# A graph-network kernel on one core: search for edge rows, late keys, order of work at stage borders

## The diff under test

1. Search: the first destination of each row of 425 edges and of the next one come as an input of their own (`row_ends`), loaded first. ScalarE, not VectorE, converts the 85 samples of each row, with a column of row offsets beside them, so that each gather needs one count product (before: two) and two VectorE instructions; each gather starts on its own result.
2. Layer-norm statistics of x are made chunk by chunk; keys(0) runs ahead of the first. Keys 1 to 4 are made at blocks 4, 10, 16 and 23 (before: 1, 2, 3, 4), and their transposes use another PSUM bank.
3. In the layers ScalarE does both sigmoids of a chunk ahead of the copy of the next sum (`aggregated`).
4. Around the decoder, `decode1` and `decode2` of the last chunks stand later in TensorE's list; ScalarE, not VectorE, makes the high halves of the first three chunks of the second input.
5. ScalarE's `projected_hi` copy of a chunk stands behind the ReLUs of the next. `turned` alternates between two banks and two buffers (aggS, rS), and the product of the check stands earlier.

```diff
...
-    NORMS = [(0, 2), (2, NC)]
+    NORMS = [(c, c + 1) for c in range(NC)]
     S0 = 64.0
     S1 = 1024.0
 
...
-        KEYS_AT = range(1, KW)
+        KEYS_AT = {4: 1, 10: 2, 16: 3, 23: 4}
+        assert all(b + 1 < k * (PW // J) for b, k in KEYS_AT.items())
         PART = {16: (0, 4), 18: (0, 5), 20: (0, 6)}
         PART.update({8 + 2 * g: (0, g) for g in range(4)})
...
                       allow_small_or_imprecise_dtypes=True).then_inc(window_starts, 1)
-            pool.memset(row_len, float(RL * NS)).then_inc(row_len_set, 1)
+            pool.iota(samp[:, NS:NS + 1], [[0, 1]], base=-RL, channel_multiplier=RL * NS,
+                      allow_small_or_imprecise_dtypes=True).then_inc(window_starts, 1)
             pool.iota(wtop_p, [[-W * PW, KW]], base=int(TOP), channel_multiplier=-W,
                       allow_small_or_imprecise_dtypes=True).then_inc(window_starts, 1)
+            pool.memset(steps, float(RL)).then_inc(steps_set, 1)
+            pool.memset(last_start, float(E - SL)).then_inc(steps_set, 1)
             pool.memset(mhalf[:, :], -0.5).then_inc(mhalf_set, 1)
             pool.memset(ident[:, :], 0.0).then_inc(ident_set, 1)
...
             pool.memset(mv[:, :, :], 1.0).then_inc(small_set, 1)
 
-            pool.wait_ge(rows_found, 1)
             for k in range(KW):
+                pool.wait_ge(rows_found, k + 1)
                 pool.indirect_dma_start(out=Gt[:, k, :, :].rearrange("p s h -> p (s h)"), out_offset=None, in_=edges[:, :],
                                         in_offset=bass.IndirectOffsetOnAxis(ap=idx[:, k:k + 1], axis=0)
                                         ).then_inc(edges_gathered[k], 16)
...
             pool.tensor_tensor(dinv[0:P, :], deg[0:P, :], mhalf[:, 0:1].to_broadcast([P, T]), ALU.pow).then_inc(roots_ready, 1)
             def low_half(c):
 
-                pool.wait_ge(input2_hi, c + 1)
+                pool.wait_ge(input2_hi_early, c + 1) if c < EARLY else pool.wait_ge(input2_hi, c + 1 - EARLY)
                 for u0, nu, k in parts(c):
                     last = pool.tensor_tensor(V16[0:k, u0:u0 + nu, 1, :], hidden2(k, u0, nu),
                                               V16[0:k, u0:u0 + nu, 0, :], ALU.subtract)
...
 
-            dve.wait_ge(samples_loaded, 32)
-            link(nc.vector.tensor_scalar(samp, samp_i[:, :, 0], -1.0, TOP, ALU.mult, ALU.add))
+            dve.wait_ge(row_ends_loaded, 16)
+            link(nc.vector.tensor_scalar(ends, ends_i, -1.0, TOP, ALU.mult, ALU.add))
             dve.wait_ge(window_starts, 1)
-            link(nc.vector.tensor_scalar(full, wtop, samp[:, NS - 1:NS], None, ALU.is_lt))
-            nc.vector.scalar_tensor_tensor(part, wtop, samp[:, 0:1], full, ALU.is_lt, ALU.subtract).then_inc(compares_ready, 1)
-            dve.wait_ge(window_starts, 3)
-            dve.wait_ge(samples_counted, 1)
-            link(nc.vector.tensor_tensor(inrow, PS[0][0:PW, 0:KW * NS].rearrange("p (k n) -> p k n", k=KW),
-                                         wtop_p.unsqueeze(2).to_broadcast([PW, KW, NS]), ALU.is_gt))
-            link(nc.vector.tensor_reduce(cnt, inrow, AX.X, ALU.add))
-            link(nc.vector.scalar_tensor_tensor(cnt, cnt, float(RL), PS[1][0:PW, 0:KW], ALU.mult, ALU.add))
-            link(nc.vector.tensor_scalar(cnt, cnt, -float(RL), 0.0, ALU.add, ALU.max))
-            nc.vector.tensor_scalar(idx, cnt, float(E - SL), None, ALU.min).then_inc(rows_found, 1)
+            for w0, w1 in ((0, PW), (PW, KW * PW)):
+                link(nc.vector.tensor_scalar(full[:, w0:w1], wtop[:, w0:w1], ends[0:GP, 1:2], None, ALU.is_lt))
+                nc.vector.scalar_tensor_tensor(part[:, w0:w1], wtop[:, w0:w1], ends[0:GP, 0:1], full[:, w0:w1],
+                                               ALU.is_lt, ALU.subtract).then_inc(compares_ready, 1)
+            dve.wait_ge(window_starts, 4)
+            dve.wait_ge(steps_set, 2)
+            for k in range(KW):
+                dve.wait_ge(samples_counted, k + 1)
+                found = PS[k][0:PW, 0:NS + 1]
+                link(nc.vector.scalar_tensor_tensor(inrow[:, k, :], found[:, 0:NS], wtop_p[:, k:k + 1], steps, ALU.is_gt, ALU.mult,
+                                                    accum_out=cnt[:, k:k + 1]))
+                nc.vector.scalar_tensor_tensor(idx[:, k:k + 1], found[:, NS:NS + 1], cnt[:, k:k + 1], last_start, ALU.add, ALU.min
+                                               ).then_inc(rows_found, 1)
 
 
             def norm_stats(t0, t1, of):
...
+            keys(0)
             first_norm(0)
-            keys(0)
-            dve.wait_ge(onehot_iotas, 2)
+            dve.wait_ge(onehot_iotas, 1)
             for b in range(NBT):
                 onehots(b)
                 if b in KEYS_AT:
-                    keys(b)
-                if b == 1:
-                    first_norm(1)
+                    keys(KEYS_AT[b])
+                if b % 2 == 0 and b // 2 + 1 < NC:
+                    first_norm(b // 2 + 1)
...
             def high_half(c):
-                if c == 0:
-                    dve.wait_ge(sum_ready, L * NC)
                 dve.wait_ge(input2_ready, CU[c][0] + CU[c][1])
...
                             added_loops(g)
-                    if l == L - 1 and c == NC - 1:
-                        for c1 in range(4):
-                            high_half(c1)
                     if 1 <= c <= NC:
                         n0, w = CH[c - 1][0] * P, width(c - 1)
...
                         nc.vector.tensor_tensor(rS[:, 0:w], PS[IB][:, 0:w], rS[:, 0:w], ALU.add).then_inc(new_input, 1)
-                    if l == L - 1 and 2 <= c < NC:
+                    if l == L - 1 and c == NC - 1:
+                        high_half(EARLY)
+                    if l == L - 1 and 2 <= c < NC - 1:
                         decoder_bias(c - 2)
                     if c >= 2 and l < L - 1:
                         n0, w = CH[c - 2][0] * P, width(c - 2)
...
                         checked_loops()
+                    if l == L - 1 and c == NC - 1:
+                        decoder_bias(c - 2)
                     if l == L - 1 and 2 <= c < NC:
                         decoded(c - 2)
                         norm_scales(c - 2)
                     if l == L - 1 and c == NC:
+                        decoder_bias(c - 2)
                         high_half(4)
-                        decoder_bias(c - 2)
                         decoded(c - 2)
                         norm_scales(c - 2)
...
-            pe.wait_ge(compares_ready, 1)
+            pe.wait_ge(window_starts, 4)
+            pe.wait_ge(samples_converted, 1)
             for k in range(KW):
-                ks = slice(k * PW, (k + 1) * PW)
-                nc.tensor.matmul(PS[0][0:PW, k * NS:(k + 1) * NS], part[:, ks], samp, start=True, stop=True)
-                last = nc.tensor.matmul(PS[1][0:PW, k:k + 1], full[:, ks], row_len, start=True, stop=True)
-            last.then_inc(samples_counted, 1)
+                pe.wait_ge(compares_ready, 1 if k == 0 else 2)
+                nc.tensor.matmul(PS[k][0:PW, 0:NS + 1], part[:, k * PW:(k + 1) * PW], samp,
+                                 start=True, stop=True).then_inc(samples_counted, 1)
 
             def transposed_keys(k):
 
                 if k == 0:
                     pe.wait_ge(ident_set, 2)
+                else:
+                    pe.wait_ge(state_encoded, (1, 4, NC, NC)[k - 1])
+                if k == KW - 1:
+                    pe.wait_ge(comb_copied, L)
                 pe.wait_ge(keys_ready, k + 1)
-                if k >= 1:
-                    pe.wait_ge(keys_copied, k)
                 for h, v in enumerate((pf, kf)):
-                    last = nc.tensor.transpose(PS[KEYB][0:SL, h * PW:(h + 1) * PW], v[:, k, :], ident[0:PW, 0:PW])
+                    last = nc.tensor.transpose(PS[EC2][0:SL, h * PW:(h + 1) * PW], v[:, k, :], ident[0:PW, 0:PW])
                 last.then_inc(keys_transposed, 1)
 
...
                 pe.wait_ge(state_encoded, NC)
+                pe.wait_ge(keys_copied, 4)
                 if l >= 1:
                     pe.wait_ge(comb_copied, l)
...
+                    pe.wait_ge(keys_copied, 1 + sum(k < off + ENC for k in KEYS_AT))
                     nc.tensor.matmul(PS[EC2][:, 0:w1], enc2, rS[:, 0:w1], start=True, stop=True).then_inc(enc2_product, 1)
                 if off % 2 == 1 and s < NC:
                     pe.wait_ge(x_copied, s + 1)
...
                     pe.wait_ge(enc1_relu, NC)
                 if g == 0 and q == 2:
                     pe.wait_ge(encoded_lo, NC)
                 if g == 0 and q == 3:
-                    pe.wait_ge(comb_copied, L)
+                    pe.wait_ge(keys_copied, KW)
                 for t in range(t0, t0 + nt):
                     for h in range(2):
...
                         aggregate(agg_bank(q), w, n0, l, ready=ready, between=between).then_inc(sum_ready, 1)
-                    if l == L - 1 and 2 <= c:
+                    if l == L - 1 and 2 <= c < NC - 1:
```

(141 more changed lines are left out.)

## What the kernel has to compute

```python
def gnn0(x, edge_index, ...):                     # E = 53125
    src, dst = edge_index
    h = jnp.maximum(x @ enc_w1.T + enc_b1, 0.0) @ enc_w2.T + enc_b2
    def step(h, w):                               # five layers
        m = h @ w
        agg = jax.ops.segment_sum(m[src], dst, num_segments=n_nodes)
        gi = agg @ gru_wih.T + gru_bih
        gh = h @ gru_whh.T + gru_bhh
        r = jax.nn.sigmoid(ir + hr); z = jax.nn.sigmoid(iz + hz)
        n = jnp.tanh(i_n + r * h_n)
        return (1.0 - z) * n + z * h
    h = jnp.maximum(h, 0.0)
    return jax.nn.sigmoid(jnp.maximum(h @ dec_w1.T + dec_b1, 0.0) @ dec_w2.T + dec_b2)

def gnn1(x, edge_index, W1, b1, W2, b2):          # normalized adjacency with loops
    h = jax.nn.relu(spmm(x) @ W1.T + b1)
    return spmm(h) @ W2.T + b2

x = x + gnn0(jnp.maximum(layernorm(x), 0.0), ...)
x = x + gnn1(jnp.maximum(layernorm(x), 0.0), ...)
```

## Baseline

| stretch (us) | what runs there | TensorE busy | VectorE busy | ScalarE busy | granted clock |
|---|---|---|---|---|---|
| 0 to 20 | loads, search, gathers, first keys | 5.06 | 9.27 | 1.67 | 1.00 |
| 20 to 50 | counting blocks, start of the encoder | 14.40 | 29.10 | 13.21 | 0.89 |
| 50 to 100 | counting blocks, encoder, first sums | 46.21 | 48.93 | 45.27 | 1.00 |
| 100 to 150 | counting blocks, first sums | 47.81 | 43.63 | 43.76 | 1.00 |
| 150 to 168 | first gates | 13.91 | 4.13 | 8.12 | 1.00 |
| 220 to 550 | layers | 324.16 | 95.24 | 125.55 | 1.00 |
| 550 to 620 | last layer, decoder | 65.86 | 36.18 | 29.52 | 0.98 |
| 620 to 680 | last gates, start of the second network | 55.75 | 19.50 | 15.38 | 0.97 |
| 730 to 800 | last sums, output | 61.51 | 12.10 | 4.31 | 0.95 |

### Its profile

The page is one execution under the profiler, slowest core; times in us unless marked ns, Lnnn a source line. Parts: engine busy times, 40 slices in busy tenths (PEclk is TensorE's granted clock), DMA queues, the critical chain, the costliest instruction groups (busy, mean ns, idle before and its releaser), DMA issues.

```text
span 799.7 us, 9315 instructions
## 1 busy us (share of the span) xinstructions
PE 735.3 (92%) x3802; PEld 375.1 (47%) x3802; DVE 329.2 (41%) x652; ACT 322.9 (40%) x446; POOL 39.2 (5%) x49
## 2 busy tenths in 40 slices
PE   2379999899989999999999999999997799999996
PEld 2256656434534445444444444444444445555443
DVE  4999998452402325032250322545645521213101
ACT  0378988662433425243262422523345411221000
POOL 4300000000000000000000000120011210000000
PEclk9989999999999999999999999999999999999999
DMA  6000010342310224003140031420002000000001
GB/s 170 7 1 2 1 70 2 55 100 46 70 23 1 60 54 75 11 7 73 35 83 2 14 66 35 85 80 1 1 0 97 1 1 1 1 1 2 26 14 44
DMA packets 78553, 28.37 MB, mean 35 GB/s; under 512 B 70100, under 2 KB 77653, under 8 KB 78378
## 3 DMA queue, kind: packets, MB, share of 16 engines
q1 hardware_dynamic: 75738, 26.01, 15.1%
q10 hardware_dynamic: 2528, 1.06, 0.6%
q0 software_dynamic: 240, 0.66, 0.3%
HBM read 8.03 MB, written 2.60 MB: 13 GB/s over the span
## 4 chain that ended last, share of the span: by engine, by line
PE 78%; DVE 11%; ACT 5%; DMA 3%; issue 2%; SPq 1%; POOL 0%; ACTq 0%; DVEq 0%
PE PSA L1134 30%; PE PSA L1287 15%; PE PSA L1213 5%; DVE CT L799 4%; PE PSA L1146 3%; PE PSA L1157 3%; PE PSA L1155 3%; PE PSA L1148 3%; PE PSA L1154 3%; PE PSA L1150 3%; PE PSA L1080 3%; DMA H<-yS 2%; PE PSA L1275 2%; PE PSA L1263 1%; ACT AT L1444 1%
## 5 line engine op out<-in xcount | busy, mean ns | idle before, releaser
L1134 PE MATMUL PSA<-AT,H 128*128 128x512 fp8e3 (+1 forms) x1522 | 287.5, 348 | 5.6 <-DMA H<-yS 4.8
L1134 PEld LDWEIGHTS PSA<-AT,H 128*128 128x128 f16 x1522 | 131.5, 98 | 163.8 <-issue 12.6
L1002 DVE SCALAR_TENSOR_TENSOR rS<-PSA,bias,rS 128x512 f32<-128x512 f32 (+1 forms) x35 | 23.9, 682 | 292.4 <-ACT rS L1528 292.4
L1487 ACT ACTIVATE aggS<-PSA 128x512 f32<-128x512 f32 (+1 forms) x35 | 19.1, 545 | 216.4 <-PE PSA L1157 206.2
L1444 ACT ACTIVATE AT<-PSA 128x1000 fp8e3<-128x1000 f32 (+1 forms) x79 | 92.2, 1235 | 26.1 <-PE PSA L1080 26.0
L799 DVE TENSOR_TENSOR CT<-CT 128x2048 bf16<-128x2048 bf16 x80 | 92.4, 1203 | 6.1 <-PE PSA L1080 4.7
L1418 ACT ACTIVATE CTL<-AT 128x3125 fp8e3<-128x3125 fp8e3 (+1 forms) x25 | 69.9, 2795 | 0.0
L1080 PE MATMUL PSA<-CT 128*128 128x125 bf16 x625 | 47.6, 230 | 21.1 <-DVE CT L799 18.0
L1287 PE MATMUL PSA<-CT,H 128*128 128x512 fp8e3 (+1 forms) x336 | 66.9, 357 | 0.0
L1287 PE MATMUL PSA<-CT,AT 128*128 128x512 fp8e3 (+1 forms) x336 | 66.7, 357 | 0.0
L1080 PEld LDWEIGHTS PSA<-CT 128*128 128x128 bf16 x625 | 41.6, 102 | 34.7 <-DVE CT L799 23.7
(11 more groups left out here) (162 smaller groups left out, 645.3 us busy)
## 6 DMA issues: line engine op xcount, KB each, us to landing
AT<-scale_scratch SPq DMA_DIRECT2D x1, 1562.5 KB, 6.3
H<-in_x SPq DMA_DIRECT2D x1, 1536.0 KB
out<-AT SPq DMA_DIRECT2D x6, 256.0 KB
comb_scratch<-CT SPq DMA_DIRECT2D x1, 960.0 KB, 4.1
comb<-comb_scratch SPq DMA_DIRECT2D x5, 192.0 KB, 2.8
H<-yS SPq DMA_TRANSPOSE x48, 2.5
H<-in_x SPq DMA_DIRECT2D x1, 512.0 KB, 6.8
CT<-AT SPq DMA_TRANSPOSE x25, 4.0
```

What stands on the lines that cost most here:

```text
L1134: last = nc.tensor.matmul(bank[:, 0:w], H16[:, l % 2, t, h, :], AT3[:, t, n0:n0 + w], start=(t == 0 and h == 0), stop=(t == T - 1 and (h = ...
```

## Forecast, written ahead of the run

VectorE was taken to bound the kernel up to about 73 us, then TensorE with ScalarE close behind. Gains of 5.5 + 2.5 + 4 + 7 + 4 = 23 us gave 779 us, with 769 to 791 holding it 8 times in 10.

## Measured

The edit saved 3.3% of the run time.

The changed kernel takes 776.13 us (median of 775.22 to 776.69) against 801.5 us (798.94 to 803.88): a ratio of 0.967 (95% interval 0.965 to 0.969), 25.4 us less. The profiled execution has a span of 773.4 us.

The account below looks back on a forecast made before the run.

Parts of the forecast that it names:

- the start: Head, before the first block: first gather issued at about 7.5 us instead of 13.67, giving 5.5 to 6 us.
- the decoder: Decoder border: gates and partial sums fill TensorE's idle 4.14 and 2.48 us and the half-pace products there, 7 us.
- the end: End of kernel: the 1.85 us wait, the slower matmuls behind it and part of the last wait go, 4 us.
- the keys: Blocks before 73 us: two of four late key sets leave the part VectorE bounds, counted as 2.5 of 3.7 us.
- the layers: Layers: sigmoids ahead of the copy remove most of TensorE's 4.1 us reset-gate wait, borders add a little, 4 us.
- a little more: Borders between layers: they lose a little more waiting, counted within the 4 us for the layers.
- somewhat: First gather: loads of x that still run slow it somewhat; no separate size given within the 5.5 to 6 us.
- nearly as full: Blocks before 73 us: ScalarE is nearly as full as VectorE, so late keys count 2.5 of 3.7 us.
- The strongest counter-case: Later sums: copy behind two sigmoids and ScalarE's high halves delay TensorE about 1 us in each of 31, ending near 811 us.

## Looking back

### Why the prediction was right in total, and where its terms were not

The forecast was 779 us as a sum of five gains (5.5 to start the blocks earlier, 2.5 for late keys, 4 in the layers, 7 at the decoder, 4 at the end); the kernel takes 776.13 us, 25.4 us less than before and not 23. Three terms were too large (the start, the decoder, the end), two were too small (the keys a little, the layers by far), and the errors cancelled: that the total came within 3 us is in part luck.

- **Main cause: the order of ScalarE's list in the layers, 10 to 13 us, forecast as 4.** ScalarE used to copy the next sum before it did the two sigmoids of the chunk at hand. That copy waits until TensorE has done the last of the six gate products, so the sigmoids, whose own products were done, started late: at the border shown below the reset sigmoid by 2.3 us, and the rest of the path to the new state by about 2 us. With the copy put first again in the changed kernel the time rose to 786.24 us (10.1 us more); with only this order changed in the kernel before it fell from 801.63 to 788.70 us (12.9 us less). The failing step was the size: the forecast took the one row in which TensorE waits for the sigmoid (4.1 us), and put the borders between layers down as "a little more" within the same 4 us. The late sigmoid also delays the state that is moved back for the next layer, and the waits view had that in a row of its own, with another engine's name: the sums waited 4.8 us for H<-yS and 0.8 us for H<-H. The three rows add up to 9.7 us. A third place that it feeds is the decoder: there the kernel with this order alone gained 3.8 us more (it was 9.2 us ahead of the kernel before at the start of layer 5 and 13.0 us ahead behind the decoder).

The border from layer 2 to layer 3 shows it; first the kernel before, then the changed one (timeline, all engines; L1157 and L1171 are the last gate product):

```profile
303.80 1.02 PE L1157 MATMUL PSA<-aggS,comb 128*128 128x512 f32 x2
...
304.91 0.60 ACT L1487 ACTIVATE aggS<-PSA 128x512 f32<-128x512 f32 x1 [9.42 <-PE PSA L1157]
305.41 0.68 ACT L1528 ACTIVATE rS<-PSA,bias 128x512 f32<-128x512 f32 x1
...
321.98 1.25 PE L1134 MATMUL PSA<-AT,H 128*128 128x512 fp8e3 x5 [0.51 <-DMA H<-yS]
```

```profile
291.09 0.69 ACT L1550 ACTIVATE rS<-PSA,bias 128x512 f32<-128x512 f32 x1 [9.44 <-PE PSA L1168]
291.75 1.02 PE L1171 MATMUL PSA<-aggS,comb 128*128 128x512 f32 x2
...
292.87 0.60 ACT L1504 ACTIVATE aggS<-PSA 128x512 f32<-128x512 f32 x1 [0.23 <-PE PSA L1171]
```

Before, the reset sigmoid starts 1.61 us after the last gate product started; afterwards 0.66 us before it. The two together are the 2.3 us.

- **Start of the blocks, forecast 5.5 to 6 us, got 2.9.** The search itself went as forecast (gather issued at 6.77 us; 7.5 was named). The step that failed is that the loads of x would slow the gather only "somewhat": of the 6.2 us by which it was to be issued earlier, the forecast took off 0.2 to 0.7, but it took 6.95 us from issue to landing and not 2.82. With the 1,536 KB load of x held until the gather had landed, the gather took 3.09 us, the first block started 3.75 us earlier and the kernel took 771.76 us, 4.4 us less than the changed kernel. An earlier issue had moved the gather beside the large load: while it ran, the DMA engines were full (their busy share reads 1.12), and in the kernel before, where it came later, the share was 0.14. The Trainium skill says in "DMA: Bandwidth & Descriptors", section "Queues, rings and completion order", that each DMA engine takes turns, packet by packet, between the queues that have work for it; the two traces agree as far as they go, with 6.95 us beside the load and 3.09 us without it; they don't show the turns themselves.

- **Late keys, forecast 2.5 us, measured 3.5.** With the keys made early again the kernel took 779.61 us, and the chain passed to TensorE 3.69 us later, just two sets of 1.86 us. The deduction made for ScalarE, "nearly as full", was a misreading: from the first block until the chain passed to TensorE, ScalarE was busy 34.7 of 54.0 us in the kernel before and VectorE 53.1. Even so, only 5.6 us of the 2.9 + 3.7 us are there when the chain passes to TensorE; about 1 us went elsewhere in that part. The statistics, now in seven pieces, would explain it: 20 full tiles have theirs made in that stretch and not 16, 6.2 us of VectorE against 5.0, as fewer are made ahead of the first block. A run that undoes this was not made.

- **Decoder, forecast 7 us by filling TensorE's idle places: the mechanism was wrong.** Filling them was worth nothing: with TensorE's old order put back and all else kept the kernel took 774.54 us, against 776.13. The idle 4.14 us that the forecast counted were not on the path: in the kernel before, the chain that ended last leaves TensorE at 606.75 us and comes back to it at 635.33 us. In between it runs through the chain of chunk after chunk (gates, decoder, statistics, root, scales) on ScalarE, VectorE and GpSimd. TensorE, when it skips one wait, meets the next, 3.32 us for the last low half of the second network's input that it needs there. The changed kernel does gain 4.9 us between chunk 1 of layer 5 and the sum of the last node pairs in the second network (16.1 us ahead of the kernel before, then 21.0). With the copy ahead of the sigmoids again the lead grows by only 2.4 us there (from 7.4 to 9.8), so 2.5 of the 4.9 us belong to the order of ScalarE's list. For the other 2.4 us the traces point at ScalarE too. In the kernel before:

```profile
618.17 3.66 ACT L1426 ACTIVATE CTL<-CT 32x512 fp8e3<-32x512 fp8e3 x8
...
622.54 0.69 ACT L1528 ACTIVATE rS<-PSA,bias 128x512 f32<-128x512 f32 x1
...
623.34 0.75 DVE L1002 SCALAR_TENSOR_TENSOR rS<-PSA,bias,rS 128x512 f32<-128x512 f32 x1 [3.49 <-ACT rS L1528]
```

Eight small copies (`last_pairs` in the code) stood in the chain that ended last, ahead of the sigmoids of chunk 5 (622.54 us, 13.6 us after the layer's last sum ended). The change moved them as well, to 594.44 us, where ScalarE waited anyway, and now those sigmoids start 9.1 us after that sum. VectorE's four high halves, which the change gave in part to ScalarE, were not what the chain waited for: VectorE idled 3.49 us after them. That move cost something instead: GpSimd's low halves now run earlier, at 598.02 us, and beside them two small VectorE instructions of the chain take 1.11 and 1.08 us instead of 0.16 each. This part is read from the traces, and no run isolates it.

- **End, forecast 4 us, measured 2.4.** With one bank and one buffer the waits of 1.85 and 1.31 us returned and the time rose to 778.57 us. The forecast had added 1.7 us because the sum behind the wait took 12.21 us instead of 10.52; in the experiment the same wait of 1.85 us left it at 10.52. In the profiled kernel with only ScalarE's order changed it was 12.20 again. So the clock fell there in two of the three traces that have this wait, and its cost is not one to count in full; what decides it was not found.

- **The strongest counter-case did not come about.** It had the copy of each sum, now behind two sigmoids, hold TensorE up by about 1 us in each of 31 sums (31 us more than 779 would be 810, not the 811 named). The copy starts as soon as the last gate product is through (0.23 us of waiting), and in most chunks a sum of 10.6 us runs before its result is wanted.

Most of the time is accounted for as follows: 10.1 us order of ScalarE's list (with its 2.5 us at the decoder), 3.5 us late keys and 2.4 us the end, all by runs. By the traces alone: 2.9 us earlier first block; 2.4 us rest of the decoder border; 0.7 us in the second network, where TensorE waited 1.2 us for a ReLU and now waits 0.3 and 0.2 us; and 1.3 us for the table of the sigmoid, which is now loaded while TensorE works (147.16 us) and before stood in front of the first sigmoid (158.54 us). That makes 23.3 us; with the 1 us off that went elsewhere in the blocks, some 3 of the 25.4 us are assigned to nothing. Part of them may be half clock, of which the kernel before shows more (mean granted clock 0.988 against 0.997); no run separates it.

### What to carry to other kernels

When an engine's list holds an instruction that waits long ahead of others that are ready, look for every wait downstream that its lateness feeds, also those that the waits view books under a DMA or another engine, and add them up: here 4.1 us were three rows of 9.7 us, and 10 to 13 us in all. Idle time of TensorE beside a dependent chain is a gain only if the chain gets shorter; here filling it only moved the wait. And ask of each transfer that starts earlier what is on the DMA engines at the new time; here holding a large load back for one small gather was worth another 4.4 us.

### What the runs showed of the hardware

- A gather of 128 rows of 1 KB, issued at the same time in both, landed after 6.95 us beside a 1,536 KB load and after 3.09 us without it.
- Two small VectorE instructions took seven times as long beside GpSimd's. In the changed kernel, from its timeline:

```profile
598.02 3.38 POOL L721 TENSOR_TENSOR H<-HT,H 128x512 f16<-128x512 f32 x3
598.09 1.11 DVE L890 SCALAR_TENSOR_TENSOR lnsc<-dinvU,lnsc 128x4 f32<-128x4 f32 x1 [1.12 <-POOL lnsc L727]
599.23 1.08 DVE L891 SCALAR_TENSOR_TENSOR lnb<-mv,lnsc 128x4 f32<-128x4 f32 x1
...
612.82 0.16 DVE L890 SCALAR_TENSOR_TENSOR lnsc<-dinvU,lnsc 128x4 f32<-128x4 f32 x1 [1.12 <-POOL lnsc L727]
```

The same instruction on four columns takes 1.11 us beside GpSimd's subtractions and 0.16 us without them; the 1.11 and 1.08 us are each about as long as one of the three GpSimd instructions (3.38 us together). The Trainium skill has it in "SBUF — State Buffer", section "SBUF: two separate sides": VectorE, when it reads two SBUF inputs, and GpSimd take a shared pair of ports in turn, each for a whole instruction. The trace agrees. This stands in the decoder's chain, ahead of the sigmoids of chunk 5; in the kernel before, both took 0.16 us there.
- Behind a wait of 1.85 us at the same place TensorE ran the following 48 products in 12.21 us in the kernel before (granted clock 0.88 from 755 to 769 us) and in 12.20 us with only ScalarE's order changed, but in 10.52 us in the changed kernel with its end undone (granted clock 1.00).
